# Recommendation-model kernel: eight tables fetched by matmul in two of four quarters, a reordered start, and V copied two rows at a time

**Profile.** One profiled execution on the slowest core, in us unless ns is written; L12 is line 12 of the kernel. 1 busy time (PEld: TensorE's weight loads), 2 busy tenths in 40 slices (PEclk: granted clock), 3 DMA queues, 4 the chain that ended last, 5 costly groups with the idle time before them and its releaser, 6 DMA issues.

```text
span 149.1 us, 5517 instructions
## 1 busy us (share of the span) xinstructions
PE 135.1 (91%) x2404; PEld 117.3 (79%) x2404; DVE 91.7 (61%) x276; ACT 83.6 (56%) x183; POOL 85.9 (58%) x87
## 2 busy tenths in 40 slices
PE   5999799799786797999999998999999899999992
PEld 5866466367685666997989898799989799989991
DVE  2698499999999998999970953757048603000000
ACT  5716407989763429596453799045489844450031
POOL 1777777777779877877777778777774000000000
PEclk9999999999999999999999999999999999999999
DMA  4994455930111411100101411100151000040000
GB/s 152 314 268 130 118 104 101 262 85 12 18 18 24 99 22 24 13 13 13 15 15 18 103 36 24 17 17 15 17 115 24 9 7 4 4 103 12 9 4 1
DMA packets 9998, 8.81 MB, mean 59 GB/s; under 512 B 3173, under 2 KB 8661, under 8 KB 9974
## 3 DMA queue, kind: packets, MB, share of 16 engines
q1 hardware_dynamic: 6806, 5.07, 13.4%
q0 software_dynamic: 2592, 1.33, 7.4%
q10 hardware_dynamic: 576, 2.05, 3.9%
HBM read 6.67 MB, written 0.00 MB: 45 GB/s over the span
## 4 chain that ended last, share of the span: by engine, by line
PE 60%; SPq 14%; DMA 10%; ACT 10%; issue 4%; DVE 0%
PE bank L421 15%; PE bank L346 9%; PE bank L443 8%; SPq L305 8%; DMA table_sb<-in_tbl 7%; PE bank L405 7%; PE bank L371 5%; PE bank L492 4%; ACT diag L585 4%; ACT wgt L655 3%; DMA gram<-sums_raw 2%; SPq L300 2%; PE bank L469 2%; SPq L281 2%; PE bank L470 2%
## 5 line engine op out<-in xcount | busy, mean ns | idle before, releaser
L323 POOL DMA_INDIRECT emb<-in_tbl,idx x81 | 85.2, 1051 | 27.3 <-issue 24.4
L538 ACT ACTIVATE sums<-bank 128x432 f32<-128x432 f32 x32 | 17.0, 533 | 23.1 <-PE bank L421 23.1
L443 PE MATMUL bank<-sums,wgt 128*128 128x128 f32 x208 | 24.3, 277 | 1.6 <-ACT sums L538 0.8
L443 PEld LDWEIGHTS bank<-sums,wgt 128*128 128x128 f32 x208 | 23.5, 192 | 2.8 <-ACT sums L538 1.7
L585 ACT ACTIVATE diag<-emb_t 32x256 f32<-32x256 f32 (+1 forms) x48 | 24.1, 502 | 0.4
L371 PE MATMUL bank<-w_pairs,sums 128*128 128x352 f32 x52 | 18.0, 506 | 1.1 <-ACT v_or_prod L626 1.1
L626 ACT ACTIVATE v_or_prod<-bank 128x352 f32<-128x352 f32 x26 | 11.6, 465 | 12.0 <-PE bank L371 9.9
L421 PE MATMUL bank<-diag,prod 128*32 128x108 f32 x512 | 15.0, 263 | 2.4 <-issue 1.4
L748 DVE TENSOR_TENSOR v_or_prod<-v_or_prod 128x40 f32<-128x40 f32 (+18 forms) x71 | 16.8, 324 | 0.3
L371 PEld LDWEIGHTS bank<-w_pairs,sums 128*128 128x128 f32 x52 | 10.8, 211 | 7.8 <-issue 1.7
L793 DVE STREAM_TRANSPOSE emb_t<-emb 128x256 f32<-128x256 f32 (+3 forms) x24 | 8.0, 369 | 13.0 <-DMA emb<-in_tbl,idx 13.0
(11 more groups left out here) (99 smaller groups left out, 189.9 us busy)
## 6 DMA issues: line engine op xcount, KB each, us to landing
emb<-in_tbl,idx POOLq DMA_INDIRECT x81, 3.0
sums<-sums_raw SPq DMA_DIRECT2D x8, 160.0 KB
sums<-in_w_t ACTq DMA_DIRECT2D x2, 512.0 KB, 4.5
wt<-in_W_top SPq DMA_DIRECT2D x2, 512.0 KB, 8.6
ids_row<-in_ids_of SPq DMA_DIRECT2D x3, 312.5 KB
sums<-in_w_t ACTq DMA_DIRECT2D x1, 640.0 KB, 7.9
gram<-sums_raw SPq DMA_DIRECT2D x40, 8.0 KB
table_sb<-in_tbl SPq DMA_DIRECT2D x4, 156.2 KB
```

What stands on the lines that cost most here:

```text
L323: nc.gpsimd.indirect_dma_start(out=emb[:, q, f * K:(f + 1) * K], out_offset=None, in_=tables[ORDER[f]], in_offset=bass.IndirectOffsetOnAxi ...
L443: nc.tensor.matmul(z2_bank[:, 0:P], wgt1[:, l, :], sums1[:, l, :], start=(l == 0), stop=False)
L538: nc.scalar.activation(sums1[:, :, n * G1 * NG:(n + 1) * G1 * NG].rearrange("p l (t g) -> p l t g", g=NG), sum1_banks[n % 3][:, 0:G1 * W1] ...
```

**Starting point.**

- time, median of 3 (lowest to highest): 151.21 us (151.2 to 155.47)
- the profiled execution: time, span: 150.92 us, 149.1 us
- instructions: 5517
- busy: TensorE matmul / weight load: 135.1 us (91%) / 117.3 us (79%)
- busy: VectorE / ScalarE / GpSimd: 91.7 us (61%) / 83.6 us (56%) / 85.9 us (58%)
- indirect gathers (L323): 81, 85.2 us busy, 1051 ns each
- V's copies out of PSUM (L626): 26, 11.6 us busy, 465 ns each
- lists 1 and 2 (L421, L405), first lists of quarters 0 to 3: 38.88, 70.06, 96.09 and 119.13 us after the span's start

**Reference program.**

```python
e = jnp.stack([tbl_0[ids[:, 0]], ..., tbl_25[ids[:, 25]]], axis=1)      # (B, 26, 32)
x1 = einsum('bik,bjk,hij->bhk', e, e, W1) + b1[None, :, None]           # W1 (128, 26, 26)
x2 = einsum('bik,bjk,hij->bhk', x1, e, W2) + b2[None, :, None]          # W2 (128, 128, 26)
z = jnp.sum(jnp.concatenate([x1, x2], axis=1), axis=-1)                 # (B, 256)
h = jnp.concatenate([z, dense_ctx], axis=1)
h = jnp.maximum(h @ W_top1 + b_top1, 0.0)                               # 272 -> 512
h = jnp.maximum(h @ W_top2 + b_top2, 0.0)                               # 512 -> 256
y = h @ W_top3
```

**Change tried.**

- Quarters 0 and 2 have eight marked tables (before: quarter 0 alone). In quarter 2 three indirect gathers fall away, and three candidate matmuls with their masks come in.
- V's rows are copied two at a time, 128x704 in one activation; the first four PSUM banks become one tensor for it.
- The loads are in another order: the first indices go out from ScalarE's queue, the second and third parts of W2 from SyncE's queue behind the tables; tables of 125 partitions are loaded as 112 + 13; the index rows are loaded for 128 partitions instead of 125.
- The candidates of quarter 0 come after 8 of V's matmuls (before 10), the first laying before the 17th copy (before the 18th). The second half of diag is cleared by ScalarE (two activations) and no longer by VectorE (a memset of 128x3456), and VectorE makes the marks of quarter 0 ahead of the mask.
- The matmuls that spread quarter 0's indices contract over 128 partitions (119 of them zero) instead of 9, and eight warming matmuls stand ahead instead of six.
- The lists of kind two come one place earlier among those of kind one. In quarter 0 the matmuls of kind one have 64 output rows instead of 32, so half as many.
- z(0) is copied between the laying of quarter 1's second and third groups (before: behind both).

```diff
--- before.py
+++ after.py
@@ -22,14 +22,16 @@
 OF, NF, RP = 13, 9, 10
 ROWS = {13: 1250, 14: 1000, 15: 1000, 16: 1250, 17: 1000, 19: 1250, 20: 1000, 21: 1250}
 SMALL = list(ROWS)
+
+PIECES = {125: ((0, 112), (112, 125)), 100: ((0, 100),)}
 NS, NSV = 5, 3
 NALL = NS + NSV
-WIDE = (0,)
-
-WARM_LOADS, WARM_LISTS = 6, 10
+WIDE = (0,2)
+
+WARM_LOADS, WARM_LISTS = 8, 10
 NA = 125
 
-FETCH_AT, LAY_AT = 10, 17
+FETCH_AT, LAY_AT = 8, 16
 CLEAR = SQ * (F + 1) * NG // 2
 assert RP == 10 and all(n % RP == 0 and n // RP <= NA for n in ROWS.values())
 
@@ -112,12 +114,12 @@
 
         early = sb("early", [P, B])
         y_sb = early[0:1, :]
-        ids_small, ids_small_f = early[0:NF, 0:P].bitcast(I32), early[0:NF, P:2 * P]
+        ids_small, ids_small_f = early[0:NF, 0:P].bitcast(I32), early[:, P:2 * P]
         low_f, quot, quot_big, quot_rp = (
             early[:, 2 * P + i * NF * NQ:2 * P + (i + 1) * NF * NQ].rearrange("p (f q) -> p f q", f=NF) for i in range(4))
         hot_first = sb("hot_first", [NA, NALL * P])
-        ids_row = [None, *(sb(f"ids_row{q}", [NA, len(marked(q)) * P], I32) for q in range(1, NQ))]
-        hot_of_quarter = [hot_first[:], *(r[:].bitcast(F32) for r in ids_row[1:])]
+        ids_row = [None, *(sb(f"ids_row{q}", [P, len(marked(q)) * P], I32) for q in range(1, NQ))]
+        hot_of_quarter = [hot_first[:], *(r[0:NA].bitcast(F32) for r in ids_row[1:])]
         marks_sb = sb("marks_sb", [P, 2 + RP])
         low_id = sb("low_id", [P, NF, NQ])
         mask = sb("mask", [P, NF, NQ, RP])
@@ -163,15 +165,19 @@
         h1_sb = sb("h1_sb", [P, M1, P])
         h2_sb = sb("h2_sb", [P, M2, P])
 
-        bank = [ctx.enter_context(nc.psum_tensor(f"bank{i}", [P, 512], F32)) for i in range(8)]
+
+        four_banks = ctx.enter_context(nc.psum_tensor("four_banks", [P, 4, 512], F32))
+        bank = [*(four_banks[:, i] for i in range(4)),
+                *(ctx.enter_context(nc.psum_tensor(f"bank{i}", [P, 512], F32)) for i in range(4, 8))]
         sum1_banks, sum2_banks, turn_banks = bank[0:3], bank[3:5], bank[5:8]
 
-        LISTS = [(two, n - two) for n in range(T1) for two in (False, True) if not two or 1 <= n < 1 + T2]
-        FIRST_AFTER, SECOND_AFTER, THIRD_AFTER = (True, 0), (True, 2), (False, 7)
+        LISTS = [(two, n) for n in range(T1) for two in (False, True) if not two or n < T2]
+        FIRST_AFTER, SECOND_AFTER, THIRD_AFTER = (True, 0), (True, 3), (False, 7)
         z2_bank, z1_bank, h1_bank = bank[5:8]
 
         ids_in = [sem(f"ids_in{i}") for i in range(2)]
         small_in = sem("small_in")
+        small_cleared = sem("small_cleared")
         small_cast = sem("small_cast")
         spread = sem("spread")
         w1_in = sem("w1_in")
@@ -266,19 +272,25 @@
         def spread_ids(j):
             return bank[4 + j // 4][0:NA, j % 4 * P:(j % 4 + 1) * P]
 
+        def w2_of(c):
+            return slice(FIRST[c], FIRST[c] + N_OF[c])
+
         y_out = z1_bank[0:1, 3 * P:4 * P]
+
+        ids_q = ids.rearrange("(q p) f -> p q f", p=P)
 
         @block.sync
         def _(sp):
-            ids_q = ids.rearrange("(q p) f -> p q f", p=P)
-            sp.dma_start(idx[:, 0], ids_q[:, 0]).then_inc(ids_in[0], 16)
             sp.dma_start(ids_small[:], ids_of[:, 0:P]).then_inc(small_in, 16)
             sp.dma_start(cols_sb[:], columns).then_inc(cols_in, 16)
             sp.dma_start(marks_sb[:], marks).then_inc(marks_in, 16)
             sp.dma_start(idx[:, 1:], ids_q[:, 1:]).then_inc(ids_in[1], 16)
             for j, f in enumerate(SMALL):
-                n = ROWS[f] // RP
-                sp.dma_start(table_sb[0:n, j], tables[f].rearrange("(a b) k -> a (b k)", b=RP)).then_inc(tables_in, 16)
+                rows = tables[f].rearrange("(a b) k -> a (b k)", b=RP)
+                for a, b in PIECES[ROWS[f] // RP]:
+                    sp.dma_start(table_sb[a:b, j], rows[a:b]).then_inc(tables_in, 16)
+            for c in range(1, 3):
+                sp.dma_start(w2_sb[:, w2_of(c)], w2_t[:, w2_of(c)]).then_inc(w2_in[c], 16)
             sp.wait_ge(padded, 2)
             sp.dma_start(wt1_d[0:ND], w_top1[2 * P:]).then_inc(dense_in, 16)
             sp.dma_start(dense[0:ND], dense_t).then_inc(dense_in, 16)
@@ -287,7 +299,7 @@
                     if n:
                         sp.dma_start(ids_row[q][:, i * P:(i + n) * P].rearrange("a (f s) -> a f s", f=n),
                                      bass.AP(ids_of.tensor, ids_of.offset + (SMALL[i] - OF) * B + q * P,
-                                             [[0, NA], [B, n], [1, P]])).then_inc(row_in[q], 16)
+                                             [[0, P], [B, n], [1, P]])).then_inc(row_in[q], 16)
             sp.dma_start(wt1[:], w_top1[0:2 * P].rearrange("(c p) n -> p c n", p=P)).then_inc(mlp_in, 16)
             sp.dma_start(wt2[:], w_top2.rearrange("(c p) n -> p c n", p=P)).then_inc(mlp_in, 16)
 
@@ -330,7 +342,7 @@
             def candidates_of(q):
 
                 if q == 0:
-                    pe.wait_ge(tables_in, 16 * NALL)
+                    pe.wait_ge(tables_in, 16 * sum(len(PIECES[ROWS[f] // RP]) for f in SMALL))
                 pe.wait_ge(hot_ready, q + 1)
                 if q:
                     pe.wait_ge(masked_ready, until(q))
@@ -355,7 +367,7 @@
 
             pe.wait_ge(small_cast, 1)
             for j, f in enumerate(marked(0)):
-                mm = nc.tensor.matmul(spread_ids(j), at(ident[0:NF], f - OF, (0, NA)), ids_small_f[:], start=True, stop=True)
+                mm = nc.tensor.matmul(spread_ids(j), at(ident[:], f - OF, (0, NA)), ids_small_f[:], start=True, stop=True)
             mm.then_inc(spread, 1)
 
             pe.wait_ge(pairs_built, 1)
@@ -366,8 +378,8 @@
                         pe.wait_ge(w2_in[c], 16)
                 if l == FETCH_AT:
                     candidates_of(0)
-                if l >= 4:
-                    pe.wait_ge(v_out, l - 3)
+                if l >= 4 and l % 2 == 0:
+                    pe.wait_ge(v_out, l - 2)
                 nc.tensor.matmul(bank[l % 4][:, 0:NCOL], w2_sb[:, ORDER[l], :], w1_pairs[:],
                                  start=True, stop=True).then_inc(v_filled, 1)
             pe.wait_ge(masked_ready, NALL)
@@ -410,6 +422,8 @@
                 if n == 0:
                     pe.wait_ge(one_ready, q + 1)
                     pe.wait_ge(last_diag_ready, q + 1)
+
+                strip = HC if q else 2 * HC
                 n1 = q * T1 + n
                 if n < 3:
                     bank_free(q, n)
@@ -417,8 +431,8 @@
                     pe.wait_ge(sum1_out, n1 - 2)
                 for t in range(n * G1, (n + 1) * G1):
                     o = t % G1 * W1
-                    for r in range(0, P, HC):
-                        mm = nc.tensor.matmul(sum1_banks[n % 3][r:r + HC, o:o + W1], weights(q, t, r, HC),
+                    for r in range(0, P, strip):
+                        mm = nc.tensor.matmul(sum1_banks[n % 3][r:r + strip, o:o + W1], weights(q, t, r, strip),
                                               moving(q, t, 0), start=True, stop=True)
                 mm.then_inc(sum1_filled, 1)
 
@@ -588,6 +602,7 @@
 
             def lay_first(q):
                 act.wait_ge(emb_turned, 3 * q + 2)
+                act.wait_ge(ones_made, 2)
                 lay(q, 0)
                 lay(q, 1).then_inc(first_diag_ready, 1)
 
@@ -595,35 +610,33 @@
                 act.wait_ge(emb_turned, 3 * q + 3)
                 lay(q, 2).then_inc(last_diag_ready, 1)
 
-            def w2_of(c):
-                ls = slice(FIRST[c], FIRST[c] + N_OF[c])
-                act.dma_start(w2_sb[:, ls], w2_t[:, ls]).then_inc(w2_in[c], 16)
-
+            def clear(i):
+                return nc.scalar.activation(at(diag[:], i * CLEAR, (1, CLEAR)), at(zero[:], 0, (0, CLEAR)), ACT.Copy)
+
+            act.dma_start(idx[:, 0], ids_q[:, 0]).then_inc(ids_in[0], 16)
             act.dma_start(w1_sb[:], w1).then_inc(w1_in, 16)
-            w2_of(0)
-
-            def clear(i):
-                nc.scalar.activation(at(diag[:], i * CLEAR, (1, CLEAR)), at(zero[:], 0, (0, CLEAR)), ACT.Copy).then_inc(cleared, 1)
-
+            act.dma_start(w2_sb[:, w2_of(0)], w2_t[:, w2_of(0)]).then_inc(w2_in[0], 16)
             act.wait_ge(zero_made, 1)
-            clear(0)
-            w2_of(1)
+            clear(0).then_inc(cleared, 1)
             act.wait_ge(w1_in, 16)
             nc.scalar.activation(at(w1_pairs[:], 0, (LIST1[1], 2), (1, NU)),
                                  at(w1_flat, FIRST[0] * (F + 1), ((FIRST[1] - FIRST[0]) * (F + 1), 2), (F + 1, NU)), ACT.Copy)
             nc.scalar.activation(at(w1_pairs[:], LIST1[2], (1, NA2)), at(w1_flat, FIRST[2] * (F + 1), (F + 1, NA2)), ACT.Copy)
             act.wait_ge(cols_in, 16)
             nc.scalar.activation(w1_pairs[:, ONES:ONES + 1], b1, ACT.Copy).then_inc(squares_laid, 1)
-            w2_of(2)
-            clear(1)
-            for l in range(F):
+            clear(1).then_inc(cleared, 1)
+            for l in range(0, F, 2):
```

(39 more changed lines are left out.)

**After the run.** Faster: a run takes 2.4% less time than it did.

The kernel takes 148.28 us (median of four, 147.76 to 148.52) against 151.31 us before on the same chip: a ratio of 0.9761, 95% interval 0.9724 to 0.9799, so about 2.4% faster. The profiled execution took 148.52 us with a span of 146.7 us (before 150.92 and 149.1).

The account below looks back on a forecast made before the run. Two chains, TensorE's work and GpSimd's gathers, were taken to bound the kernel, the gathers setting quarter 3: 3.75 + 0.34 = 4.1 us earlier, nothing changed behind it, 151.2 - 4.1 = 147.1 us, between 145.0 and 149.3.

Parts of the forecast that it names:

- The tables come before they are wanted, about 12 us, and the candidates end five us earlier.: Start of the kernel: the new load order ends TensorE's wait for tables until 17.58 us; eight candidates (4.58 us) end earlier.
- TensorE some 5 us early at quarter 3.: TensorE's chain by itself: about 5 us from the start, 1.7 us paid back, about 0.7 won, quarter 3 some 5 us early.
- a laying forecast 4.1 us earlier: ScalarE's last laying before quarter 3: the gather chain's 3.75 us plus 0.34 us of slack start quarter 3 near 115.0.
- the first list: near 34 forecast: Quarter 0's first list on TensorE, 38.88 us before, was to start near 34, making TensorE about 5 us early.
- the pair copies: ScalarE's copies ahead of the first list: nine at 0.47 us become five at about 0.75, helping it start near 34.
- Three more candidates cost 1.7 us.: Quarter 2 on TensorE: three added candidates pay back 4.58 / 8 x 3 = 1.7 us of the earlier start.
- Earlier lists of kind two win about 0.7 us.: Quarters 1 and 2: lists of kind two end earlier, so TensorE wins about 0.7 us where it waits for gram.
- The gathers hold quarter 3, and TensorE waits for the last laying.: Start of quarter 3: GpSimd's last gather sets transposes and last laying; TensorE's gain beyond 4.1 us becomes a wait.
- Three gathers fewer move their chain by 3.75 us.: GpSimd's serial gathers before quarter 3, 1.25 us each from start to end: three fewer move the chain 3.75 us.

**Why the prediction was right in its direction and range, and where its argument failed.**

The kernel was forecast at 147.1 us, 4.1 us faster, in a range of 145.0 to 149.3; it takes 148.28, 3.0 us faster than the 151.31 us measured beside it, and the profiled span fell by 2.4 us, from 149.1 to 146.7.

**The main cause of the outcome.** TensorE works almost without a gap from its first list to the end (busy for 103.6 of 110.5 us), and that list starts 2.70 us earlier (36.18 instead of 38.88 us), after which quarter 0's lists take 1.31 us less and the two stretches that held waits for gram take 1.55 us less. Against that stand 1.70 us for three more candidates and 1.46 us of smaller losses: -2.70 - 1.31 - 1.55 + 1.70 + 1.46 = -2.40 us, the whole difference of the spans. The earlier start rests on the order and form of the loads: with them alone put back the first list came at 45.14 us and the kernel took 158.3 us.

- *The tables come before they are wanted, about 12 us, and the candidates end five us earlier.* Right, but the five us (measured 4.81) were not the tables' alone. TensorE waited for them until 17.58 us before and starts the candidates at 12.77 now, without a wait. The wait itself was 1.08 us; 1.2 us are two rows of V fewer ahead, 0.31 us an earlier start of V, and 2.2 us faster passes of V, which the prediction did not count. With the loads alone put back, the candidates started at 18.94 and the kernel took 158.3 us. The windows of the traces of before and after, in this order (window, length, busy times and counts of TensorE, weight loads, VectorE, ScalarE, GpSimd, granted clock, DMA share, GB/s), show the loads:

```profile
12.00:14.00 2.00, 2.00 (x8) 1.32 (x7) 1.39 (x1) 1.35 (x3) 1.39 (x3) 1.00 0.37 114
14.00:16.00 2.00, 2.00 (x8) 1.30 (x7) 1.85 (x5) 1.49 (x5) 1.70 (x2) 1.00 0.44 132
```

```profile
10.00:12.00 2.00, 2.00 (x8) 1.11 (x8) 1.86 (x6) 1.15 (x3) 1.39 (x3) 1.00 1.04 370
12.00:14.00 2.00, 2.00 (x9) 1.36 (x8) 1.54 (x9) 1.57 (x3) 1.62 (x2) 1.00 1.04 302
```

  Before, the DMA engines were 0.37 to 0.44 busy, at 114 to 132 GB/s, while the tables were still on the way; after, they were fully busy, at 302 to 370 GB/s. The Trainium skill, in "DMA: Bandwidth & Descriptors", section "Why a DMA increments its semaphore by 16 and not by 1", says that a copy is spread over the largest number of engines, up to 16, that divides its outer dimension; by that, as an estimate from the page, 125 partitions go to 5 engines and 112 to 16. The trace agrees in that the engines were half idle in these windows before and full after. It does not show more: with the loads put back but the index rows left in their new form, the share was 0.78 from 12 to 16 us and the tables still came late, and no run changed the split alone.

- *TensorE some 5 us early at quarter 3.* This step failed; it is 2.44 us. The terms as written, 4.9 - 1.7 + 0.7, gave 3.9 and not 5, a slip. The slip mattered: at 3.9 TensorE would have reached quarter 3 behind a laying forecast 4.1 us earlier, and there would have been no wait. The term that was mis-sized most is the first list: near 34 forecast, 36.18 measured. From the candidates to the first list it takes 23.41 us now and took 21.30 before. One part is that moving the candidates ahead of two of V's rows only puts 1.2 us of V behind them. The other is the pair copies, which were booked as a gain. They take 757 ns for two rows instead of 465 for one, and 1.9 us less of ScalarE in all, but TensorE paces them. A bank of a pair is free for TensorE only when both rows are out, and TensorE's wait behind the first laying grew from 1.11 to 1.71 us. With single copies put back, candidates to first list took 22.49 instead of 23.41 us (21.30 + 1.19 + 0.92 = 23.41), and the kernel 148.55 us, no different from the new kernel.
- *Three more candidates cost 1.7 us.* Right for the candidates themselves: 4.49 instead of 2.79 us. What they cost TensorE in all was mis-sized. With the three gathers put back in their place, TensorE was ready for quarter 3 77.05 us after its first list instead of 80.36, so the price is about 3.3 us. The rest is a wait for z(0)'s copy ahead of them and slower lists in quarters 1 and 2 (0.62, 0.48 and 0.32 us more in those stretches than before; part of the slower lists goes with the order of the lists, see the next point).
- *Earlier lists of kind two win about 0.7 us.* Right in mechanism, too small: 0.76 and 0.79 us, one for each of quarters 1 and 2. With the old order put back, both waits for gram returned (1.34 and 0.64 us) and the way from the first list to quarter 3 grew by 1.51 us, 2.36 us in the stretches with the waits less 0.90 us of lists that ran faster in the old order.
- *Not foreseen: the wider strips.* In quarter 0 half as many matmuls of 64 rows replace those of 32. Two gaps of 0.50 and 1.38 us for which the trace names no wait (it calls them issue) vanished. With the narrow strips back, gaps of 0.60 and 1.00 us returned, the stretch took 12.25 instead of 11.15 us and the kernel 150.1 us. The prediction said nothing of this part.
- *Not foreseen: full-width spreading and two more warming matmuls.* With the matmuls that spread the indices back at 9 partitions and six warming matmuls instead of eight, V's first 16 passes took 6.40 instead of 4.90 us, the candidates started at 14.32 instead of 12.77, and the first list came 1.60 us later. So 1.55 of the 4.81 us by which the candidates start earlier hang on this part, and that they came so close to the forecast five us is in part luck. Which of the two changes does it was not tried apart. The granted clock is shown as 1.00 in these stretches; the difference is read from the passes. In the timeline of the kernel before, TensorE's weight loads for V follow each other at 0.59 us first and at 0.30 us (7 in 2.13) from 12.03 us on:

```profile
10.86 0.34 PEld L371 LDWEIGHTS bank<-w_pairs,sums 128*128 128x128 f32 x1 [0.25 <-issue]
11.44 0.34 PEld L371 LDWEIGHTS bank<-w_pairs,sums 128*128 128x128 f32 x1 [0.25 <-issue]
12.03 2.13 PEld L371 LDWEIGHTS bank<-w_pairs,sums 128*128 128x128 f32 x7 [0.25 <-issue]
```

  The Trainium skill, in "TensorE: Matmul & The Clock Gate", section on the HAM clock gate, says that the array runs at 1.2 or 2.4 GHz by how busy it has been. The factor of two between the passes fits these levels, while the granted clock of 1.00 in the profile does not show the lower one, so that the slow passes ran at 1.2 GHz is likely and not shown.
- *The gathers hold quarter 3, and TensorE waits for the last laying.* This step failed in its chain. TensorE's wait was about 0.15 us, and the laying it waited for did not hang on the gathers. The trace names no wait there; it is read from TensorE's last step to the list, 0.47 us against 0.32 before, and from the 0.14 us between the end of the laying and the list, the same as where the trace names the wait. The second group of quarter 3 was transposed by 104.47 us, ScalarE began to lay at 108.76, behind its copies of quarter 2's lists, and ended at 116.55; the first list of quarter 3 came at 116.69. The prediction also looked at the wrong gathers: ScalarE starts laying once the *second* group is transposed, and then needs 7.8 us for all three groups. Before, the second group's transposes ended at 110.59 us and ScalarE laid from 110.63 to 118.79, with a wait of only 0.31 us for the last group inside. The gathers do hold the quarter when the three are put back: ScalarE then waited 3.64 us for the second group's transposes and TensorE 3.95 us for the laying, and TensorE's granted clock fell to 0.50 for about 3 us after that, so the rest took 31.9 instead of 30.0 us. The span was 148.3 us although its first list had started 0.74 us earlier. Counted from the first list the fewer gathers are worth 112.86 - 110.52 = 2.3 us, net of the candidates.
- *Three gathers fewer move their chain by 3.75 us.* The last transposes moved by 3.84 us, but that the two agree is luck. The gathers also began 1.50 us earlier, with the first indices loaded from another queue, and the last gather ended 5.10 us earlier (108.78 instead of 113.88), while the transposes followed it by 2.78 instead of 1.52 us. With the three gathers put back, the last transposes came only 1.34 us later (112.90). GpSimd's first gather, before and after:

```profile
4.34 1.10 POOL L323 DMA_INDIRECT emb<-in_tbl,idx  x1 [2.87 <-DMA idx<-in_ids]
```

```profile
2.84 1.10 POOL L335 DMA_INDIRECT emb<-in_tbl,idx  x1 [1.37 <-DMA idx<-in_ids]
```

That the time lies in the range is thus in part luck. The total came out near the forecast because errors lie on opposite sides: the earlier start was over-sized by 2.2 us and two gains in the lists were missed or under-sized by 1.31 and 0.85 us; the smaller losses of 1.46 us were missed as well (3.9 - 2.2 + 1.31 + 0.85 - 1.46 = 2.4 us). What stays open: how much of the load change is the split of the tables and how much the place of W2; whether the full-width spreading or the two more warming matmuls made V's passes faster; what the gaps without a named wait are; and why ScalarE paused 1.77 us in the run with single copies.

**What to carry to other kernels.**

When an engine runs without gaps to the end, add up its stretches one by one, and write every term into the sum: an earlier start is worth its whole length only until the next chain catches up (here 7.8 us of ScalarE's laying, which begins with the second group's transposes or with the end of ScalarE's copies, whichever is later). Removing work from that chain can pay although it costs the busy engine. Behind a wait that has gone, look for the chain that ends next: here it ended 0.14 us before the list. Copying several results in one instruction saves busy time of the copying engine, but frees buffers later; where the producer set the pace, as here, it gained nothing. And the two waits of TensorE of 3.95 and 6.10 us cost more than themselves, as the slow clock behind them took another 1.9 and 2.8 us.

**What the runs showed of the hardware.**

- With five marked tables in quarter 2, a wait of 3.95 us ahead of a list was followed by a granted clock of 0.50 (1.2 GHz) from about 118 to 121 us; work had resumed at 116.44, so the clock fell about one us later and not at once. In the run with the old loads TensorE stood idle for 6.10 us from 12.84 on, the clock fell while it still waited (0.76 on average from 16 to 19 us), and it was 0.50 when the candidates ran (19 to 22 us).
- ScalarE's copy out of PSUM takes 465 ns for 128x352, 533 for 128x432 and 757 for 128x704: about 0.83 ns for each element added, (757 - 465) / 352.
- Matmuls with 64 output rows are no faster by themselves than twice as many with 32. From the first list to the next work are 0.94 us with them (36.18 to 37.12) and 0.78 us with twice as many 32-row strips (36.27 to 37.05). What they save is the gaps for which no wait is named, 1.60 us, and the net is 1.10 us.
